# Where the second softmax of a router takes its exponentials: ScalarE, or GpSimd as powers of e

**Trace summary.** One profiled execution on the slowest core, in us unless ns is written; L12 is line 12 of the kernel. 1 busy time (PEld: TensorE's weight loads), 2 busy tenths in 40 slices (PEclk: granted clock), 3 DMA queues, 4 the chain that ended last, 5 costly groups with the idle time before them and its releaser, 6 DMA issues.

```text
span 238.9 us, 4664 instructions
## 1 busy us (share of the span) xinstructions
PE 204.2 (85%) x1568; PEld 175.6 (74%) x1568; DVE 171.0 (72%) x635; ACT 47.2 (20%) x112; POOL 162.2 (68%) x300
## 2 busy tenths in 40 slices
PE   0189886699999999999998678879898999999980
PEld 0168664488888888888887566667776999999980
DVE  0089999436768767877655566669668699999992
ACT  2024664000001001010000100010117444444250
POOL 7849999999987877878799711112203687777761
PEclk9999999799999999999999999999999999999996
DMA  7999999999999999999999999999986001111112
GB/s 142 212 172 106 106 104 105 108 105 106 106 105 106 104 106 105 105 107 105 107 105 104 108 104 105 106 101 99 68 252 209 3 22 44 50 44 36 49 49 69
DMA packets 27628, 24.18 MB, mean 101 GB/s; under 512 B 5955, under 2 KB 26452, under 8 KB 27604
## 3 DMA queue, kind: packets, MB, share of 16 engines
q0 software_dynamic: 21312, 16.79, 77.1%
q1 hardware_dynamic: 5552, 6.56, 9.3%
q10 hardware_dynamic: 740, 0.54, 0.9%
HBM read 72.10 MB, written 2.10 MB: 311 GB/s over the span
## 4 chain that ended last, share of the span: by engine, by line
DMA 36%; DVE 28%; PE 17%; POOL 9%; issue 7%; DVEq 1%; ACT 1%; ACTq 0%; POOLq 0%
DMA adj_home<-in_adj_dram 32%; PE bank L883 15%; DVE adj_home L759 7%; DMA wg<-in_L_gnn_weight_dram 4%; DVE y_parts L547 4%; POOL adj_home L364 3%; DVE turned_home L518 3%; DVE x_res L549 3%; DVE bn L486 3%; DVE adj_home L750 2%; DVE adj_home L739 2%; POOL adj_home L446 1%; POOL x_res L430 1%; DVE mv L489 1%; DVE mv L765 1%
## 5 line engine op out<-in xcount | busy, mean ns | idle before, releaser
L883 PE MATMUL bank<-y_parts,turned_home 128*128 128x257 f16 x1024 | 120.8, 276 | 12.2 <-DVE turned_home L518 8.8
L883 PEld LDWEIGHTS bank<-y_parts,turned_home 128*128 128x128 fp8e4 x1024 | 100.3, 99 | 29.4 <-issue 9.8
L368 POOL DMA_DIRECT2D adj_home<-in_adj_dram x116 | 64.1, 558 | 0.9 <-POOLq L999 0.9
L518 DVE STREAM_TRANSPOSE turned_home<-adj_home 128x256 uint32<-128x256 uint32 x127 | 48.4, 419 | 19.3 <-DMA adj_home<-in_adj_dram 19.1
L418 POOL TENSOR_TENSOR var<-mv,eps_const 128x1 f32<-128x1 f32 x31 | 6.0, 193 | 39.6 <-DVE mv L577 39.5
L964 PEld LDWEIGHTS bank<-adj_home,turned_home 128*128 128x128 f32 x256 | 30.4, 192 | 0.9
L964 PE MATMUL bank<-adj_home,turned_home 128*128 128x128 f32 x256 | 30.7, 275 | 0.0
L299 ACT ACTIVATE xn_hi<-bank 128x512 fp32r<-128x512 f32 x7 | 4.2, 598 | 125.1 <-PE bank L863 125.1
L329 ACT ACTIVATE turned_home<-bank,b_sel 128x512 f32<-128x512 f32 x28 | 18.5, 694 | 19.6 <-PE bank L937 19.5
L843 PE MATMUL bank<-wg,xs 128*128 128x256 f32 x64 | 18.3, 436 | 3.7 <-DVE x_res L549 2.7
L759 DVE SCALAR_TENSOR_TENSOR adj_home<-adj_home,rstd,x_res 128x128 f32<-128x128 f32 x32 | 19.7, 656 | 0.4 <-POOL rstd L474 0.3
(11 more groups left out here) (139 smaller groups left out, 236.8 us busy)
## 6 DMA issues: line engine op xcount, KB each, us to landing
adj_home<-in_adj_dram POOLq DMA_DIRECT2D x116, 128.0 KB, 22.5
out_dram<-adj_home SPq DMA_DIRECT2D x60, 32.0 KB, 1.6
x_res<-in_x_dram SPq DMA_DIRECT2D x14, 128.0 KB, 7.2
adj_home<-in_adj_dram POOLq DMA_DIRECT2D x16, 64.0 KB, 41.4
adj_home<-in_L_ffn_W_dram SPq DMA_DIRECT2D x1, 1024.0 KB, 5.4
adj_home<-in_adj_dram POOLq DMA_DIRECT2D x16, 32.0 KB, 39.5
adj_home<-in_L_ffn_b_dram SPq DMA_DIRECT2D x1, 512.0 KB, 8.8
x_res<-in_x_dram ACTq DMA_DIRECT2D x2, 128.0 KB, 3.5
```

The costliest lines, as they stand in the source:

```text
L368: pool.dma_start(adj_8[s][L * q:L * q + L, :, :], adj_v[i // E8, i % E8, q]).then_inc(adj_in[s], 16)
L518: dve.transpose(adj_t[i % TURNS][:, c // P:(c + QP) // P, :, :].rearrange("p w r e -> p w (r e)").bitcast(U32) .rearrange("p w (m c) -> p ...
L883: mm = pe.matmul(p_agg[i % 4], adj_t[i % TURNS][:, t // E4, :, t % E4], y_parts[:, t, :], start=(t == 0), stop=(t == T - 1))
```

**Starting point.**

| what | value |
|---|---|
| time, median of 3 runs | 240.2 us (240.02 to 241.18) |
| the profiled execution: its own time, its span | 240.71 us, 238.9 us |
| granted TensorE clock, mean over the span | 0.983 |
| VectorE busy | 171.0 us (72%), 635 instructions |
| GpSimd busy | 162.2 us (68%), 300 instructions |
| ScalarE busy | 47.2 us (20%), 112 instructions |
| TensorE matmuls busy | 204.2 us (85%), 1568 instructions |

**Task.**

```python
x = x + gnn(layernorm(x), adj)                  # (4096, 128)
x = x + ffn(layernorm(x)[None])[0]

# in ffn: B = 1, S = 4096, E = 8, D = 128, F = 256, K = 2
logits = mean(x, axis=1) @ Wr + br
routing_weights = softmax(logits)               # first softmax
scale = where(expected_loads > capacity, capacity / expected_loads, 1.0)
routing_weights = softmax(routing_weights * scale)   # second softmax
top_w, top_i = top_k(routing_weights, 2)
top_w = softmax(top_w)                          # third softmax, over the two
h = gelu(x @ W1[e] + b1[e]); y = h @ W2[e] + b2[e]
out = layer_norm(sum_e w[e] * y[e] + x)
```

**Modification.** The second softmax's exponentials are no longer taken by ScalarE. GpSimd inverts the first sum by a power of -1, subtracts the largest share and multiplies by the inverse, and takes e to the power of the eight results. VectorE sums and inverts them, and forms the two shares' distance, between the copy of the second expert's high part and the subtraction of its low part; GpSimd's power for the third softmax follows as before. The reciprocal L687 and the product L701 on VectorE are gone.

```diff
-        e_const = sb("e_const", [P, TOPK])
+        e_const = sb("e_const", [P, E])
...
-            act.wait_ge(exp_asked, 2)
-            act.activation(route[:, EXP_2, :], route[:, TOP, :], ACT.Exp, bias=route[:, NEG_MAX_2, 0:1],
-                           scale=route[:, INV_SUM_1, 0:1], accum_out=route[:, SUM_2, 0:1]).then_inc(exp_done, 1)
...
-            pool.wait_ge(exp_done, 2)
+            pool.wait_ge(exp_done, 1)
             pool.wait_ge(weigh, 2)
-            pool.tensor_tensor(route[:, INV_SUM_2, 0:1], route[:, SUM_2, 0:1], neg_one[:, :], ALU.pow).then_inc(weigh, 1)
+            pool.tensor_tensor(route[:, INV_SUM_1, 0:1], route[:, SUM_1, 0:1], neg_one[:, :], ALU.pow).then_inc(weigh, 1)
             pool.wait_ge(weigh, 3)
-            pool.tensor_scalar(route[:, BELOW_TOP, 0:TOPK], route[:, EXP_2, 0:TOPK], route[:, EXP_2, 0:1],
-                               route[:, INV_SUM_2, 0:1], ALU.subtract, ALU.mult).then_inc(weigh, 1)
+            pool.wait_ge(top_found, 1)
+            pool.tensor_scalar(route[:, BELOW_MAX, :], route[:, TOP, :], route[:, TOP, 0:1], route[:, INV_SUM_1, 0:1],
+                               ALU.subtract, ALU.mult).then_inc(weigh, 1)
             pool.wait_ge(weigh, 4)
-            pool.tensor_tensor(route[:, EXP_3, 0:TOPK], e_const[:, :], route[:, BELOW_TOP, 0:TOPK], ALU.pow)\
+            pool.tensor_tensor(route[:, EXP_2, :], e_const[:, :], route[:, BELOW_MAX, :], ALU.pow).then_inc(exp_2_done, 1)
+            pool.wait_ge(below_top, 1)
+            pool.tensor_tensor(route[:, EXP_3, 0:TOPK], e_const[:, 0:TOPK], route[:, BELOW_TOP, 0:TOPK], ALU.pow)\
                 .then_inc(top_exp_done, 1)
...
-            link(dve.max(row(TOP), row(CAPPED)))
+            dve.max(row(TOP), row(CAPPED)).then_inc(top_found, 1)
+            dve.wait_ge(top_found, 1)
             dve.max_index(top_idx[:, :], row(TOP), row(CAPPED)).then_inc(chain, 1)
-            dve.reciprocal(row(INV_SUM_1, 1), row(SUM_1, 1)).then_inc(chain, 1)
-            links[0] += 2
+            links[0] += 1
...
                 if k == 0:
                     dve.tensor_copy(w1_hi[:, 0:P], w1_all[:, bass.ds(chosen[k] * F, P)]).then_inc(w1_ready, 1)
                     dve.tensor_copy(w1_hi[:, P:F], w1_all[:, bass.ds(chosen[k] * F + P, F - P)]).then_inc(w1_ready, 1)
-                    dve.wait_ge(chain, links[0])
-                    dve.tensor_scalar(row(NEG_MAX_2, 1), row(TOP, 1), row(INV_SUM_1, 1), -1.0, ALU.mult, ALU.mult)\
-                       .then_inc(exp_asked, 1)
                 else:
                     dve.tensor_copy(w1_hi[:, k * F:k * F + F], w1_all[:, bass.ds(chosen[k] * F, F)]).then_inc(w1_ready, 1)
+                    dve.wait_ge(exp_2_done, 1)
+                    link(dve.reduce_sum(row(SUM_2, 1), row(EXP_2), AX.X))
+                    link(dve.reciprocal(row(INV_SUM_2, 1), row(SUM_2, 1)))
+                    dve.tensor_scalar(row(BELOW_TOP, TOPK), row(EXP_2, TOPK), row(EXP_2, 1), row(INV_SUM_2, 1),
+                                      ALU.subtract, ALU.mult).then_inc(below_top, 1)
                 dve.wait_ge(w1_ready, W1_HI[k * NC + NC - 1])
                 dve.tensor_tensor(w1_lo[:, k * F:k * F + F], w1_all[:, bass.ds(chosen[k] * F, F)],
                                   w1_hi[:, k * F:k * F + F].bitcast(F32), ALU.subtract).then_inc(w1_ready, 1)
```

More of the change, by code:

```diff
@@ L95, in gnn_moe_kernel @@
         scale_32 = sb("scale_32", [P, 2])
-        (NEG_MAX_1, EXP_1, SUM_1, INV_SUM_1, WR_MEAN, CAPPED, TOP, NEG_MAX_2, EXP_2, SUM_2, INV_SUM_2, BELOW_TOP, EXP_3,
+        (NEG_MAX_1, EXP_1, SUM_1, INV_SUM_1, WR_MEAN, CAPPED, TOP, BELOW_MAX, EXP_2, SUM_2, INV_SUM_2, BELOW_TOP, EXP_3,
          SUM_3, INV_SUM_3, TOP_WEIGHTS, REST_SUM, WR_SUMS, WR_REST, WR_CENTRED, LAST_SHARE, UNREAD) = range(22)
@@ L215, in gnn_moe_kernel @@
         top_exp_done = sem("top_exp_done")
+        top_found = sem("top_found")
+        exp_2_done = sem("exp_2_done")
+        below_top = sem("below_top")
         hid_mm_done = sem("hid_mm_done")
@@ L692, in _ @@
             chosen = []
-            dve.wait_ge(chain, links[0] - 1)
+            dve.wait_ge(chain, links[0])
             for k in range(TOPK):
```

**Estimate beforehand.** VectorE's small operations up to `b2_sel`, then GpSimd's `skip`, were taken to set the end. GpSimd's exponentials at 181.5 plus VectorE's 0.64 us start the second low part 0.7 us later: 240.9 us, range 240.1 to 241.7.

**Effect.** The edit hardly moved the run time (+0.34%).

The changed kernel takes 240.94 us (median of 22 runs, 240.50 to 242.09) against 240.25 us of the kernel before (median of 22, 239.94 to 241.18). The ratio is 1.0034, with a 95% interval of 1.0026 to 1.0041; at 240.25 us that is 0.8 us (0.6 to 1.0), and the medians are 0.7 us apart. The change costs a little, less than half a per cent.

What follows compares the result with a forecast made beforehand.

Steps and rivals of the forecast that it cites:

- The path runs over VectorE to the mixed bias, then over GpSimd's `skip`: Graph to feed-forward turn: VectorE's small operations up to `b2_sel` set the end; GpSimd idles 4.2 us, then makes `skip`.
- GpSimd has its eight exponentials 2.9 us after the first sum's end: Router on GpSimd: from the sum's end at 178.59, two powers, a product and gaps give 181.5.
- The estimate of 1.6 us for eight columns of power: GpSimd's second power: one column 0.61 us, four 1.04 us, 0.14 us each, so about 1.6 us for eight.
- The danger that was named: GpSimd's eight-column power or product half a microsecond dearer, or slowed by VectorE's copies: shift 1.4 us, 241.6 us; slower 0.18.
- VectorE's three operations take 0.64 us: Before the second low part: sum, reciprocal and product take 0.64 us like L717 to L723; it begins 0.7 us later.
- Two operations that go from VectorE save about 0.2 us ahead of the wait: VectorE: small product L701 and reciprocal L687 go, about 0.2 us, all before the added wait.
- ScalarE's earlier table and Gelu are off the path: Gelu's table and first Gelus come earlier; TensorE may start its second group sooner, but its sums wait for `skip`.
- GpSimd's last power ends about a microsecond before VectorE asks for it: Router: GpSimd's last power still ends about a microsecond before VectorE needs it.
- Nothing later takes up or adds to the shift: From `b2_sel` to the end nothing can take up a shift; all behind the second low part moves by 0.7 us.

**Why the prediction was right, point by point.**

**The main cause.** VectorE gets three small operations on the path that sets the end, the sum of the eight exponentials, its reciprocal and the two shares' distance, and waits a moment for GpSimd ahead of them. Between the copy of the second expert's high part and its low part that adds 0.71 us (0.33 us became 1.04), and GpSimd's `skip`, the rows plus the bias that VectorE has mixed, comes 0.69 us later after the first softmax's sum (8.81 us became 9.50). With the three operations and the wait taken out, and GpSimd's eight powers and the early Gelu table left in, the time is that of the kernel before: 240.14 against 240.05 us, ratio 0.9998 (0.9982 to 1.0014). The measured loss of the change is 0.8 us (0.6 to 1.0 by the interval of the ratio; medians 240.25 and 240.94).

**What was said, and what came.** The forecast was a loss of 0.7 us to 240.9 us, within half a per cent; 240.94 us was measured. The mechanism was the forecast one, but that the two figures agree to 0.04 us is luck: small misses below cancel each other, and a pause of 0.2 us near the end that the traces show was not in the sum.

- *The path runs over VectorE to the mixed bias, then over GpSimd's `skip`.* Right. In the kernel before and in the changed one VectorE's first sum of the expert stage starts 1.43 us after `skip` starts (187.40 to 188.83, and 187.38 to 188.81). The waits of the changed kernel name TensorE (L968) as the releaser of that sum instead of GpSimd. But the first eight of these products, all that this sum needs, had ended by 186.97 us, while `skip` ended at 188.68 us, and the distance to `skip` is unchanged to the hundredth.
- *GpSimd has its eight exponentials 2.9 us after the first sum's end.* Right: 180.79 - 177.88 is 2.91 us. The estimate of 1.6 us for eight columns of power, drawn from one column (0.61 us) and four (1.04 us), met 1.67 us. The one-column power, put at 0.61 us, took 0.55, so the two misses cancel. The danger that was named, powers dearer by half a microsecond, did not come.
- *VectorE's three operations take 0.64 us, as the like three of the third softmax do.* They took 0.59 us from the start of the sum to the start of the low part, and the sum started 0.03 us after GpSimd's powers ended. The Trainium skill's page "VectorE: DVE Perf Modes", in "The TRN2 errata — SBUF-src ops pay a fixed extra latency per instruction", says that operations that read SBUF run slower by a fixed cost per instruction, not by a factor. The trace agrees in so far as the width hardly counts here: the sum over eight columns took 0.16 us, the one over two 0.15 us. The fixed part is not one figure for all operations: the distance of two numbers, two columns wide as well, took 0.29 us.
- *Two operations that go from VectorE save about 0.2 us ahead of the wait.* Wrong, but the sum did not use it. The second expert's high part starts 2.50 us after the first sum's end before (181.09 - 178.59) and 2.49 us after (180.37 - 177.88). From the end of the search for the positions to the first copy, between which VectorE reads the expert's number into a register, it is 0.82 us in both kernels; the reciprocal ran inside that time. And the small product between the copies was covered by the low part's wait for its own copy.
- *ScalarE's earlier table and Gelu are off the path.* Right. The table load starts 0.02 us after the first sum's end, not 2.5 us after it, and TensorE goes on to its second group without the gap it had; but its products then stop for 0.35 us until VectorE has scaled W2. In the run without VectorE's three operations the table load, the Gelu and TensorE's second group came as early, and the time was that of the kernel before. The Trainium skill's page "ScalarE: Activation LUTs", in "What ACT_TABLE_LOAD costs", gives 1283 ns for the load and about 1380 ns of draining on top. The trace has the 1.28 us and not the second part: the next activation starts 0.02 us after the load's end (179.18 to 179.20), and the measurement decides.
- *GpSimd's last power ends about a microsecond before VectorE asks for it.* It was 1.6 us (182.39 against 184.00).
- *Nothing later takes up or adds to the shift.* Not quite. In the changed kernel VectorE pauses 0.18 us near the end, with no wait, and the stretch from the first sum to the last result grew by 0.91 us (56.06 to 56.97), not by 0.69. With three idle instructions ahead of VectorE's program the pause was gone in the trace and the stretch 56.77 us. The times of the kernels with and without these three (240.92 and 240.95 us, with intervals of half a microsecond either way) can't confirm the 0.2 us.

**How the 0.71 us divide.** With the three operations alone put into the kernel before, where ScalarE has the exponentials in time, the stretch from the second high part to its low part took 0.80 us, 0.47 us more than without them. The other 0.24 us of the change are the wait for GpSimd: 0.15 us of idle time, and the sum that no longer starts while the copy ends. That the wait is the smaller part showed when the three were moved to where GpSimd had long finished: they cost 0.58 us there, and the kernel still took 240.90 us against 240.05 (ratio over all runs 1.0022, 1.0008 to 1.0036). Behind the second expert's high part they were cheaper by themselves, because the low part that follows has to wait for its own copy anyway (0.33 us from the copy's start, where the sum starts after 0.21).

**What to carry to other kernels.**

Moving a small computation off an engine that is not on the path gained nothing here, and its last steps, put on the engine that sets the end, cost up to their full start-to-start distance: about 0.2 us for an operation on eight columns or fewer. What a new hand-over costs can be summed before the run from like operations in the same trace, one column and four for eight, one sum-reciprocal-product for another. Compare two traces from a point that both share ahead of the change, not by their spans.

**What was not expected of the hardware.**

- VectorE paused 0.18 us without a wait at one instruction in all three traces of kernels with 636 VectorE instructions, in which it has the same number in the program, and not in those with 633, 635 and 638, nor when three instructions were put ahead. An unrelated edit can so add or take 0.2 us elsewhere by the traces. In all seven traces an 8 KB packet on the queue that the profile calls "instruction" starts close by and moves with the count of instructions, 0.7 us after the paused one where there is a pause; that the loading of program code makes the pause was not tested.
- GpSimd's power of two columns took 0.81 us in both executions of the changed kernel, in which VectorE subtracts low parts meanwhile, and 0.70 us with the three operations moved later, where VectorE takes the means of W2 meanwhile. It was not on the path, and the reason was not tried.
